# The first expert stage: tokens sorted by expert into 39 tiles of 256 slots, the shared expert computed densely

**Profiler page.** The page is one execution under the profiler, slowest core; times in us unless marked ns, Lnnn a source line. Parts: engine busy times, 40 slices in busy tenths (PEclk is TensorE's granted clock), DMA queues, the critical chain, the costliest instruction groups (busy, mean ns, idle before and its releaser), DMA issues.

```text
span 2039.9 us, 28501 instructions
## 1 busy us (share of the span) xinstructions
PE 1832.4 (90%) x9162; PEld 878.1 (43%) x9162; DVE 1641.1 (80%) x1431; ACT 1348.5 (66%) x1496; POOL 204.7 (10%) x154
## 2 busy tenths in 40 slices
PE   1532979999999999999999999999998989998998
PEld 1521434444444444444446444444453334455443
DVE  7655679888989898989568687877858988855998
ACT  6876158787887887887245566555546877635776
POOL 0000002000001011001440000000006910000000
PEclk7555999999999999999996999999989999988999
DMA  9996056655455555454400311111003079912321
GB/s 388 410 421 239 32 176 209 196 160 166 150 151 171 153 151 184 140 155 160 175 0 1 106 52 42 52 40 42 0 22 124 0 313 428 426 68 62 138 103 73
DMA packets 94757, 309.87 MB, mean 152 GB/s; under 512 B 15561, under 2 KB 52905, under 8 KB 80959
## 3 DMA queue, kind: packets, MB, share of 16 engines
q1 hardware_dynamic: 94674, 308.79, 42.7%
HBM read 295.78 MB, written 12.98 MB: 151 GB/s over the span
## 4 chain that ended last, share of the span: by engine, by line
PE 51%; DVE 4%; ACT 2%; issue 2%; POOL 1%; ACTq 0%; DVEq 0%; POOLq 0%
PE psum L1154 13%; PE psum L1166 13%; PE psum L1244 8%; PE psum L1102 8%; PE psum L1127 1%; PE psum L1129 1%; PE psum L1222 1%; DVE prod L1796 1%; PE psum L1141 1%; POOL halves L583 1%; PE psum L927 1%; PE psum L935 1%; PE psum L922 1%; DVE fW L1330 1%; PE psum L1132 1%
## 5 line engine op out<-in xcount | busy, mean ns | idle before, releaser
L739 ACT ACTIVATE ss<-KR,cls 128x1024 bf16<-128x1024 int16 x384 | 412.9, 1138 | 102.9 <-DVE pl L1616 102.1
L1102 PE MATMUL psum<-ph,Tt 128*128 128x512 bf16 x1536 | 416.4, 380 | 11.7 <-DVE pl L1616 11.7
L826 ACT ACTIVATE hid<-psum,fB 128x1024 f32<-128x1024 f32 x208 | 227.3, 1112 | 201.1 <-PE psum L1154 199.4
L1154 PE MATMUL psum<-hTp,fW 128*128 128x512 bf16 (+1 forms) x1248 | 294.1, 387 | 8.8 <-ACT hid L826 7.7
L1166 PE MATMUL psum<-hidp,fW 128*128 128x512 bf16 x1248 | 280.0, 379 | 4.2 <-ACT mk L842 2.2
L1613 DVE TENSOR_TENSOR ph<-ss,Ahi 128x3072 bf16<-128x3072 bf16 x128 | 228.3, 1783 | 54.4 <-PE psum L1102 50.2
L1739 DVE TENSOR_TENSOR hidp<-hid,hidp 128x1024 bf16<-128x1024 f32 x208 | 245.6, 1222 | 20.9 <-ACT hidp L820 16.0
L1102 PEld LDWEIGHTS psum<-ph,Tt 128*128 128x128 bf16 x1536 | 150.0, 98 | 195.4 <-issue 9.9
L1102 PE MATMUL psum<-pl,Tt 128*128 128x512 bf16 x768 | 228.9, 380 | 0.0
L1616 DVE TENSOR_TENSOR pl<-ss,Alo 128x3072 bf16<-128x3072 bf16 x128 | 227.8, 1780 | 0.0
L1154 PEld LDWEIGHTS psum<-hTp,fW 128*128 128x128 bf16 x1248 | 117.7, 99 | 173.5 <-ACT hid L826 38.1
(11 more groups left out here) (237 smaller groups left out, 2075.2 us busy)
## 6 DMA issues: line engine op xcount, KB each, us to landing
Ar<-in_adjT SPq DMA_DIRECT2D x64, 1024.0 KB, 11.6
Ab<-in_adjT SPq DMA_DIRECT2D x128, 512.0 KB, 3.9
A<-in_adjT SPq DMA_DIRECT2D x32, 2048.0 KB, 10.8
mB<-mk_d SPq DMA_DIRECT2D x64, 512.0 KB, 3.7
Tt<-T_d SPq DMA_DIRECT2D x128, 192.0 KB, 2.3
Tt<-Tn_d SPq DMA_DIRECT2D x128, 64.0 KB, 2.0
T_d<-tb SPq DMA_DIRECT2D x32, 192.0 KB, 1.9
RD<-rden_d SPq DMA_DIRECT2D x12, 512.0 KB, 5.0
```

What stands on the lines that cost most here:

```text
L739: last = nc.scalar.activation(ss[s % 2][:, h, :], KR[:, h, rb * RB:(rb + 1) * RB], ACT.Sigmoid, scale=STEP, bias=cls[:, ds(t * HEADS + h, 1)])
L826: nc.scalar.activation(hid[j % HB][:, :], flat[:, j % 2 * CW:j % 2 * CW + CW], func, bias=fB1[:, j:j + 1]).then_inc(act_done[k], 1)
L1102: last = nc.tensor.matmul(psum[:, 2 * h + q, :], Tt[s % AS][:, h, w, :], mv[:, q * CH:(q + 1) * CH], start=fresh and k == 0, stop=False, s ...
L1154: last = nc.tensor.matmul(psum[:, j % 2 * 2 + b, :], fW[0][x][:, j * P:(j + 1) * P], hTp[y][:, ds(q * CW + b * CH, CH)], start=(w == 0), s ...
```

**Starting point.**

| | before |
|---|---|
| median time | 2040.38 us |
| profiled execution: span | 2039.9 us |
| TensorE matmul busy | 1832.4 us (90%) |
| VectorE busy | 1641.1 us (80%) |
| ScalarE busy | 1348.5 us (66%) |
| GpSimd busy | 204.7 us (10%) |
| DMA moved | 309.87 MB, mean 152 GB/s |
| chain that ended last: TensorE's share | 51% of the span |
| of it the matmuls up (L1154) and down (L1166), both expert stages | 13% and 13% |

**Computes.**

```python
def _L0_ffn_ref(x, Wr, W1s, b1s, W2s, b2s, W1p, b1p, W2p, b2p):
    B, S, D, F, E, K = (8, 1024, 128, 512, 8, 2)
    gelu = lambda t: jax.nn.gelu(t, approximate=False)
    shared = gelu(x @ W1s + b1s) @ W2s + b2s
    rw = jax.nn.softmax(x @ Wr, axis=-1)
    topw, topi = jax.lax.top_k(rw, K)
    topw = topw / jnp.sum(topw, axis=-1, keepdims=True)
    mask = jnp.sum(jax.nn.one_hot(topi, E, dtype=topw.dtype) * topw[..., None], axis=-2)
    h = gelu(jnp.einsum('bsd,edf->bsef', x, W1p) + b1p)
    priv = jnp.einsum('bsef,efd->bsed', h, W2p) + b2p
    routed = jnp.einsum('bsed,bse->bsd', priv, mask)
    return shared + routed
...
x = x + _L0_ffn_ref(_layernorm(x, axis=-1)[None], ...)[0]
```

**Modification.** The shared expert stays dense: 4 blocks in each of 4 chunks. For the private experts every token's two choices are given slots sorted by expert, each expert's slots rounded up to whole tiles of 256, which makes at most 39 tiles. Each token's normed row (high and low parts, 512 bytes) is scattered by GpSimd to its two slots in a DRAM buffer `xs_d`, with 64 indirect DMAs of 128 rows. A loop over all 39 tiles then reads a tile's rows and its expert's weights (the expert's number is read by SyncE from SBUF) into a ring of three buffers, turns the rows with TensorE, multiplies up, applies the gelu, splits, multiplies down, and scatters the 256 result rows to a DRAM buffer `z_d` by two indirect DMAs. At the end the results come back in eight loads, are weighted by the two shares, added and turned back into `xT`. Waits are counted so that a positive number of credits (`RS`, 3) stands for the buffers that are free at the start. The diff, cut to its core (the dense second stage keeps its code, and the calculation of the slots on VectorE is left out here):

```diff
+F0 = NF0 * P
+SL = 256
+NTL = 2 * N // SL + NE - 1
...
+RS = 3
+YS = 4
...
+            def sparse_loads():
+                sp.dma_start(xs_d.rearrange("(a p) c -> p a c", p=P),
+                             zero[:, 0:2 * P].unsqueeze(1).to_broadcast([P, NCK, 2 * P])).then_inc(s_in.s, 16)
+                sp.wait_ge(g_ps, 2 * NC)
+                sp.dma_start(cs2[:, :], a["consts2"]).then_inc(s_in.s, 16)
+                sp.dma_start(bias2[:, :], a["B2r_0"]).then_inc(s_in.s, 16)
+                sp.wait_ge(f_lo, 2)
+                for i, dst in enumerate((w1_d, w2_d)):
+                    for l in range(2):
+                        sp.dma_start(dst[:, :, l * F0:(l + 1) * F0].rearrange("e p c -> p e c"),
+                                     fW[i][l][:, F0:(NE + 1) * F0].rearrange("p (e c) -> p e c", e=NE)
+                                     ).then_inc(s_in.s, 16)
+                sp.wait_ge(s_in.s, s_in.n + 112)
+                sp.wait_ge(placed.s, placed.n + 3)
+                sp.wait_ge(moved, 2 * NT * 16)
+                with sp.Fori(0, NTL // RS) as i:
+                    for s in range(RS):
+                        n = RS * i + s
+                        e = sp.value_load(tile_e[0:1, ds(n, 1)], min_val=0, max_val=NE - 1)
+                        sp.wait_ge(x_turned.s, x_turned.n + n + 1)
+                        sp.dma_start(xrow[s][:, :, :],
+                                     xs_d[ds(n * SL, SL), :].rearrange("(h p) c -> p h c", p=P)
+                                     ).then_inc(xr_in[s].s, 16)
+                        sp.wait_ge(act_done[0], A0 + n + 1)
+                        sp.dma_start(w1t[s][:, :, :].rearrange("p l c -> p (l c)"),
+                                     w1_d[ds(e, 1), :, :].rearrange("o p c -> p (o c)")).then_inc(w1_in[s].s, 16)
+                        sp.dma_start(b1t[s][:, :], a["B1r_0"][ds(e, 1), :, :].rearrange("o p c -> p (o c)")
+                                     ).then_inc(w1_in[s].s, 16)
+                        sp.wait_ge(down_done[0], D0 + n + 1)
+                        sp.dma_start(w2t[s][:, :, :].rearrange("p l c -> p (l c)"),
+                                     w2_d[ds(e, 1), :, :].rearrange("o p c -> p (o c)")).then_inc(w2_in[s].s, 16)
+                for s in range(YS):
+                    sp.wait_ge(z_out[s], 32 * ((NTL - 1 - s) // YS + 1))
+                zv = z_d.rearrange("(k p t) c -> k p t c", k=2, p=P)
+                for c in range(4):
+                    for k in range(2):
+                        sp.dma_start(zr[:, k, 8 * c:8 * c + 8, :], zv[k, :, 8 * c:8 * c + 8, :]).then_inc(mB_in[c], 16)
...
-            ffn_loads(0, *FFN0)
-            sp.wait_ge(dve_ffn0, NW * (2 * NE + 1))
+            router_loads(0, *FFN0)
+            sparse_loads()
+            sp.wait_ge(z_x.s, z_x.n + NC)
...
+            pool.wait_ge(s_in.s, s_in.n + 112)
+            pool.wait_ge(placed.s, placed.n + 2)
+            for t in range(NT):
+                pool.wait_ge(rows_ok.s, rows_ok.n + t // 4 + 1)
+                for k in range(2):
+                    pool.indirect_dma_start(
+                        xs_d, bass.IndirectOffsetOnAxis(ap=posi[:, k * NT + t:k * NT + t + 1], axis=0),
+                        hrow[:, t, :, :].rearrange("p l f -> p (l f)"), None).then_inc(moved, 16)
+            pool.wait_ge(placed.s, placed.n + 9)
+            for n in range(NTL):
+                pool.wait_ge(y_used[0], Y0 + n + 1)
+                for h in range(2):
+                    pool.indirect_dma_start(
+                        z_d, bass.IndirectOffsetOnAxis(ap=desti[:, 2 * n + h:2 * n + h + 1], axis=0),
+                        yrow[n % YS][:, h, :], None, bounds_check=2 * N - 1, oob_is_err=False
+                    ).then_inc(z_out[n % YS], 16)
...
+                def column(n):
+                    act.wait_ge(x_turned.s, x_turned.n + RS + n + 1)
+                    if n >= 2:
+                        act.wait_ge(up_done[0], U0 + 2 * (n - 1))
+                    nc.scalar.activation(xcol[n % 2][:, :, :].rearrange("p l c -> p (l c)"),
+                                         psumb[:, n % 2, 0:2 * SL], ACT.Copy).then_inc(x_ok.s, 1)
+
+                def tile_hidden(n):
+                    if n >= RS:
+                        act.wait_ge(hid_lo[0], L0 + 2 * (n - RS) + 2)
+                    act.wait_ge(w1_in[n % RS].s, w1_in[n % RS].n + 32 * (n // RS) + 32)
+                    for f in range(NF0):
+                        if f % 2 == 0:
+                            act.wait_ge(up_done[0], U0 + 2 * n + f // 2 + 1)
+                        at = (2 + n % 2 * 2) * CH + f * SL
+                        last = nc.scalar.activation(hidt[n % RS][:, f, :], flat[:, at:at + SL], ACT.Gelu,
+                                                    bias=b1t[n % RS][:, f:f + 1])
+                    last.then_inc(act_done[0], 1)
+
+                act.wait_ge(act_done[0], A0)
+                act.sem_inc(act_done[0], RS)
+                column(0)
+                for n in range(NTL):
+                    if n + 1 < NTL:
+                        column(n + 1)
+                    tile_hidden(n)
+                for t in range(NT):
+                    act.wait_ge(mB_in[t // 8], 32)
+                    nc.scalar.activation(zr[:, 0, t, :], zr[:, 0, t, :], ACT.Copy,
+                                         scale=rs[:, 6, t:t + 1]).then_inc(z_one.s, 1)
...
+            def sparse_tensor():
+                logits(0)
+                pe.wait_ge(f_lo, NC + 2)
+
+                def up(j):
+                    q, f = j // NF0, j % NF0
+                    pe.wait_ge(act_done[0], j + 1)
+                    for w, (x, y) in enumerate(parts):
+                        for b in range(2):
+                            last = nc.tensor.matmul(psum[:, j % 2 * 2 + b, :], fW[0][x][:, f * P:(f + 1) * P],
+                                                    hTp[y][:, q * CW + b * CH:q * CW + (b + 1) * CH],
+                                                    start=(w == 0), stop=(w == 2))
+                    last.then_inc(up_done[0], 1)
+
+                def down(q):
+                    if q:
+                        pe.wait_ge(y_used[0], q)
+                    for f in range(NF0):
+                        j = q * NF0 + f
+                        pe.wait_ge(hid_lo[0], HB + j + 1)
+                        for w, (x, y) in enumerate(parts):
+                            for b in range(2):
+                                last = nc.tensor.matmul(psum[:, 4 + b, :], fW[1][x][:, f * P:(f + 1) * P],
+                                                        hidp[j % 8][:, y, b * CH:b * CH + CH],
+                                                        start=(f == 0 and w == 0), stop=(f == NF0 - 1 and w == 2))
+                    last.then_inc(down_done[0], 1)
+
+                def rows(g):
+                    if g >= 2:
+                        pe.wait_ge(rows_ok.s, rows_ok.n + g - 1)
+                    for t in range(4 * g, 4 * g + 4):
+                        for l in range(2):
+                            at = (t % 4 * 2 + l) * P
+                            last = nc.tensor.transpose(psumb[:, 6 + g % 2, at:at + P], hTp[l][:, t * P:(t + 1) * P],
+                                                       identb[:, :])
+                    last.then_inc(rows_turned.s, 1)
+
+                def shares_turned(b):
+                    pe.wait_ge(r_mk8, b)
+                    for t in range(8 * b, 8 * b + 8):
+                        at = 6 * CH + t % 8 * P
+                        last = nc.tensor.transpose(flat[0:NE, at:at + P], s1[:, t, :], ident)
+                    last.then_inc(r_tr, 1)
+
+                pe.wait_ge(r_sel, 1)
+                up(0)
+                up(1)
+                rows(0)
+                rows(1)
+                up(2)
+                rows(2)
+                rows(3)
+                up(3)
+                for g in range(4, 8):
+                    rows(g)
+                pe.wait_ge(placed.s, placed.n + 1)
+                pe.wait_ge(rows_ok.s, rows_ok.n + 8)
+                pe.wait_ge(s_in.s, s_in.n + 112)
+                counts = scan[1][:, NT // 2 + NT - 1, :]
+                nc.tensor.matmul(psum[:, 6, 0:NE], upper, counts, start=True, stop=True)
+                nc.tensor.matmul(psum[:, 6, NE:2 * NE], ones, counts, start=True, stop=True,
+                                 skip_group_check=True).then_inc(placed_ps.s, 1)
+                up(4)
+                up(5)
+                pe.wait_ge(r_sel, 3)
+                shares_turned(0)
+                up(6)
+                shares_turned(1)
+                up(7)
+                shares_turned(2)
+                down(0)
+                shares_turned(3)
+                for j in range(8, 12):
+                    up(j)
+                down(1)
+                for j in range(12, NU):
+                    up(j)
+                down(2)
+                down(3)
+
+                pe.wait_ge(r_mk8, 4)
```

(209 more changed lines are left out.)

292 lines of the change are left out of this document (216 added, 76 removed).

**After the run.** Run time went up by 4.7%.

The kernel became slower: 2136.28 us (median of four runs, 2133.24 to 2139.64) against 2040.43 us, a ratio of 1.0467 with a 95% interval of 1.0452 to 1.0482. That is 96 us more, although TensorE's busy time in the changed stage fell from 386.7 to 270.3 us.

What follows compares the result with a forecast made beforehand. TensorE was taken to bound the stage, with serial waits replacing its work: loop start 1228 + loop 312 + end 25 = 1565 against 1505, about 60 us slower. Predicted 2100 us, range 2030 to 2165.

Steps and rivals of the forecast that it cites:

- Some 225 us of TensorE's matmuls go.: Dense stage on TensorE: 373 us of matmuls give way to 41 us shared expert and 105 us tiles, saving some 225 us.
- The ring of three is less deep than it looks, and a tile holds TensorE for some 4 us.: Tile loop: next rows queue behind down weights awaiting earlier down matmuls, so each tile holds TensorE about 4 us.
- The clock falls, and a tile takes 8 us, 312 us for the loop.: Tile loop: half-idle TensorE gets a lower clock; tiles take 6.7 to 9.4 us, 8 taken, 312 us in all.
- Selection and slots take 33 us, the 64 scatters 83 us, and the loop starts near 1228 us.: Stage start: loop waits for selection and slots, some 33 us, then all 64 scatters, 83 us (38 to 128).
- The 1.3 us for one scatter: Row scatters before the loop: no row priced one; taken between a 0.6 us issue and a 2.0 us landing.
- Draining, reading back and the last adds cost 25 us.: Stage end: draining the loop, reading back 4 MB and the last adds cost some 25 us.
- the mechanism and the sign: Changed stage: TensorE work gives way to serial waits, about 60 us slower; chance 0.80 slower, 0.18 faster.

**Why the prediction was right in direction and too small in size.**

The main cause of the outcome is the order of SyncE's queue. The rows of the next tile are issued behind the down weights of the tile before, which wait for TensorE's down matmuls three tiles back, and TensorE's next instruction needs just those rows. So from the fifth tile on TensorE waits for a whole load in every tile: 3.7 us in a tile of 6.8 at the full clock, and 136.5 us in 36 waits over the loop. With that one load issued ahead of the wait, and the same work, the kernel took 2011.2 us in place of 2136.3: 125 us less, more than the whole loss of 96, and less than the 2040.4 us of the kernel before.

The prediction was 2100 us (2030 to 2165) and slower; measured were 2136.3 us. Step by step:

- *Some 225 us of TensorE's matmuls go.* The dense stage did go, but TensorE's busy time in the stage fell by 116 us only (386.7 to 270.3). The tiles kept it busy for 170 us where 105 were reckoned, as the busy time of the many short matmuls includes their way through the array and many of them ran at the lower clock; and the read-back's float32 matmuls, 32 us, were left out of the sum. (A tile holds 6656 columns and not 6400, which is 0.1 us.)
- *The ring of three is less deep than it looks, and a tile holds TensorE for some 4 us.* Right: 3.7 us where the clock was full, 136.5 us in 36 waits for rows (3.8 each). The parts hold too: 1.5 us from the end of the down matmuls to the issue of the rows, where three steps of 0.6 us were reckoned, and 2.2 us from there to the turning, where 2.3 were.
- *The clock falls, and a tile takes 8 us, 312 us for the loop.* Nearly: the granted clock was 0.78 over the loop, the tiles 7.8 us apart on average and the loop 308 us. The 8 us were a choice between 6.7 and 9.4; single tiles lay between 6.6 and 9.9. With matmuls of zeros in the wait the clock was 0.99, the tiles 6.5 us apart and the total 55 us less, so the clock is a real second part of a tile. On the clock gate, the Trainium skill ("TensorE: Matmul & The Clock Gate", Part 1) says that the default state is throttled and that activity releases it; the loop agrees, 0.78 with the wait idle and 0.99 with it filled.
- *Selection and slots take 33 us, the 64 scatters 83 us, and the loop starts near 1228 us.* This term was too small, and two errors partly cancel in it. The first scatter began 24 us into the stage (1136.9), earlier than the 33 us, for which no row stood. The scatters then took 100.3 us (to 1237.2), and the first rows were turned at 1241.9. With the scatters left out the kernel took 50 us less, 42 of them ahead of the loop. The 1.3 us for one scatter was the middle between an issue and a landing on another queue; that an undisturbed one took 1.26 us with its gap is luck.
- *Draining, reading back and the last adds cost 25 us.* This is the term that missed most: 44.9 us. I sized the read-back by its bytes; it is bounded by 40 float32 matmuls, eight times 4.0 us on TensorE at a granted clock of 0.50. The lower clock would be most of the miss: the float32 matmuls of the layer norm behind it, 512 columns each, started 0.85 us apart at a granted 0.50 and 0.43 us apart at 1.00. By that ratio the read-back would take some 16 us in place of 32 at the full clock, an estimate.

So the mechanism and the sign held, and the sizes of the two ends of the stage were wrong: 11 us at the start (128.8 in place of 118 us, the 118 from 1110 to 1228) and 20 us at the end. With the loop, 4 us shorter than forecast, that makes the stage 86 us longer than before in the profiled runs where I forecast 60; another 5.6 us lie outside it.

Why a scatter was dearer than the 1.3 us that I took, the timeline of the changed kernel shows. When VectorE is nearly idle, from 1187 us on, a scatter takes 0.96 us and the gap to the next 0.30, and 64 of them would be 81 us. Earlier, beside VectorE's work, GpSimd's lines are:

```profile
1164.66 0.96 POOL L677 DMA_INDIRECT xs_d<-hrow,posi  x1 [0.30 <-issue]
1165.92 8.30 POOL L677 DMA_INDIRECT xs_d<-hrow,posi  x1 [0.30 <-issue]
1174.52 2.02 POOL L677 DMA_INDIRECT xs_d<-hrow,posi  x1 [0.30 <-issue]
```

and VectorE's:

```profile
1164.70 8.68 DVE L2175 TENSOR_TENSOR rowhot<-cs,rowf 128x8192 bf16<-128x8192 f32 x1
```

The scatter of 8.30 us ends at 1174.22, just after VectorE's one long comparison (1164.70 to 1173.38). It is not alone: all 14 scatters that took 1.43 us or more overlap an instruction of VectorE that reads SBUF and end 0.83 to 0.84 us after it, the five of 2 to 3.3 us beside instructions of 1.21 to 2.76 us. The long comparison is not slowed in turn: with the scatters left out it took 8.68 us as well. Together this is some 20 us (100.3 less 64 times 1.26). No run moved the comparison out of the way, so the link is read from these coincidences. The Trainium skill ("SBUF — State Buffer", SBUF: two separate sides) describes an exclusive lock between a VectorE instruction with two SBUF inputs and a GpSimd instruction that reads SBUF; the 8.30 us agree with it, as the comparison reads two operands there.

**What to carry to other kernels.**

A ring of three buffers is as deep as the queue that fills it: when one queue issues all loads in order, a load that waits for a late consumer holds back every load behind it, so write down for each load which instruction must have ended before its issue, and whether the engine that ends it waits for that very load. When work is removed from a full engine and the rest comes with waits, price the waits per iteration first (here 3.8 us in each of 35 tiles), and add the slower clock behind each of them. Size a read-back by its engines as well as by its bytes.

**What the runs showed of the hardware that was not expected.**

- The read-back's float32 matmuls ran at the lower clock although TensorE was busy: 31.7 of 32.0 us at a granted 0.50. The Trainium skill ("TensorE: Matmul & The Clock Gate", Part 1) tells of activity that releases the throttle; this stretch differs, the measurement decides, and nothing was released in 32 us. Float32 alone is not the reason: in the layer norm directly behind, also float32 matmuls without a gap, the clock was 0.50 from 1594.5 to 1599.1 us and 1.00 from 1599.2 to 1603.8. What sets the two apart is open.
- An indirect scatter of 128 rows cost GpSimd 0.96 us and a gap of 0.30 us when VectorE was nearly idle, and up to 8.30 us beside one VectorE instruction of 8.68 us.
- Adding 38 iterations of 14 useless matmuls made this kernel 55 us faster, as the clock in the loop rose from 0.78 to 0.99.
